# GpSimd's indirect DMAs sent in pairs, spaced by weight splitting or by waits on finished units

## What was changed

GpSimd's list is rewritten: no more than two indirect DMAs follow each other. Between the pairs stands either the splitting of weights, moved there, or a new step `spaced`, which waits until a given number of units is done (`PACE`). The gathers of the last group are spread over the pauses 0 to 4. The other engines' lists stay as they are.

```diff
--- before.py
+++ after.py
@@ -236,16 +236,20 @@
     146: "route_rest:3",
 }
 POOL_ORDER = {
-    0: "scatter:0 scatter:0 scatter:0 scatter:0 scatter:0 scatter:0 scatter:0 scatter:0 high_weights:0 scale:3 low_weights:0 "
-       "high_weights:1 scatter:1 scatter:1 scatter:1 scatter:1 scatter:1 scatter:1 scatter:1 scatter:1 scatter:1 scatter:1 scatter:1 "
-       "scatter:1 scatter:1 scatter:1 scatter:1 scatter:1 low_weights:1 high_weights:2 low_weights:2 high_weights:3 low_weights:3 "
-       "high_weights:4 scatter:2 scatter:2 scatter:2 low_weights:4 high_weights:5 scatter:2 scatter:2 scatter:2 low_weights:5 "
-       "high_weights:6 scatter:2 low_weights:6 high_weights:7 scatter:2 low_weights:7 high_weights:8 low_weights:8 gather:0 gather:0 "
-       "gather:0 gather:0 gather:0 gather:0 gather:0 gather:0 root_before:0 bias:0 gather:1 gather:1 gather:1 gather:1 gather:1 gather:1 "
-       "gather:1 gather:1 gather:2 root_behind:0 gather:2 gather:2 root_before:1 low_matched:0 gather:2 bias:1 gather:2 gather:2 "
-       "gather:2 gather:2 gather:3 gather:3 gather:3 root_before:2 gather:3",
-    2: "gather:3",
-    3: "gather:3 gather:3 gather:3 root_behind:1",
+    0: "scatter:0 scatter:0 scale:3 scatter:0 scatter:0 high_weights:0 low_weights:0 scatter:0 scatter:0 high_weights:1 "
+       "low_weights:1 scatter:0 scatter:0 high_weights:2 scatter:1 scatter:1 low_weights:2 high_weights:3 scatter:1 scatter:1 "
+       "low_weights:3 high_weights:4 scatter:1 scatter:1 low_weights:4 high_weights:5 scatter:1 scatter:1 low_weights:5 "
+       "high_weights:6 scatter:1 scatter:1 low_weights:6 high_weights:7 scatter:1 scatter:1 low_weights:7 high_weights:8 "
+       "scatter:1 scatter:1 low_weights:8 spaced:0 scatter:1 scatter:1 spaced:1 scatter:2 scatter:2 spaced:2 scatter:2 scatter:2 "
+       "spaced:3 scatter:2 scatter:2 spaced:4 scatter:2 scatter:2 spaced:5 gather:0 gather:0 spaced:6 gather:0 gather:0 spaced:7 "
+       "gather:0 gather:0 spaced:8 gather:0 gather:0 root_before:0 bias:0 spaced:9 gather:1 gather:1 spaced:10 gather:1 gather:1 "
+       "spaced:11 gather:1 gather:1 root_behind:0 spaced:12 gather:1 gather:1 root_before:1 low_matched:0 bias:1 spaced:13 "
+       "gather:2 gather:2 spaced:14 gather:2 gather:2 spaced:15 gather:2 gather:2 spaced:16 gather:2 gather:2 root_before:2 "
+       "gather:3 gather:3",
+    1: "gather:3",
+    2: "gather:3 gather:3",
+    3: "gather:3 root_behind:1",
+    4: "gather:3 gather:3",
     5: "bias:2",
     6: "root_before:3 low_matched:1",
     8: "bias:3",
@@ -254,6 +258,7 @@
     18: "root_behind:3",
     21: "low_matched:3",
 }
+PACE = (22, 24, 26, 28, 30, 32, 34, 36, 38, 53, 55, 57, 58, 60, 62, 64, 66)
 
 BANK_ORDER = {
     5: "turn:1 logits:1 turn:2 logits:2 token_scores:0 token_weights:0 sums:0 result:0 behind:0 routes:0 route_weights:0 token_scores:1 "
@@ -876,6 +881,10 @@
                 pool.indirect_dma_start(out=GY[:, gy_of(b), k, :], out_offset=None, in_=YS[s][:],
                                         in_offset=bass.IndirectOffsetOnAxis(ap=POS[s][:, k, i:i + 1], axis=0)).then_inc(gy_in[g % 2], 16)
 
+            def spaced(i):
+
+                pool.wait_ge(u_sem["mul"], PACE[i])
+
             def root(g, lo, moments, signal):
                 y, v, h, t, less_mean = (w[:, lo:lo + GB] for w in (grstd, p_a, p_b, p_c, p_d))
 
@@ -915,7 +924,7 @@
 
             pause = at_pauses(POOL_ORDER, {
                 "scale": token_scales, "high_weights": high_weights, "low_weights": low_weights, "scatter": scatter,
-                "gather": gather, "root_before": root_before, "bias": bias, "root_behind": root_behind, "low_matched": low_matched})
+                "gather": gather, "spaced": spaced, "root_before": root_before, "bias": bias, "root_behind": root_behind, "low_matched": low_matched})
 
             def low_tokens():
```

## The program it belongs to

```python
h2 = rmsnorm(X, norm2_w).reshape(B * S, d)
probs = jax.nn.softmax(h2 @ router_w, axis=-1)
topw, topi = jax.lax.top_k(probs, TOP_K)
topw = jax.nn.softmax(topw, axis=-1)
...
shared = swiglu(h2, sh_gate, sh_up, sh_down)
gate = jnp.einsum('td,edf->etf', h2, e_gate)
up = jnp.einsum('td,edf->etf', h2, e_up)
eout = jnp.einsum('etf,efd->etd', jax.nn.silu(gate) * up, e_down)
spec = jnp.einsum('etd,te->td', eout, combine)
return X + (shared + spec).reshape(B, S, d)
...
x = x + jnp.tanh(g_ffn[0]) * _L0_ffn_ref(_layernorm(x), ...)
x = x + jnp.tanh(g_xattn[1]) * _L1_xattn_ref(_layernorm(x), ctx_1024, ...)
x = x + jnp.tanh(g_ffn[1]) * _L1_ffn_ref(_layernorm(x), ...)
```

## Where the time went without the edit

| | |
|---|---|
| timed, median of 3 runs | 438.3 us (432.77 to 439.48) |
| span of the profiled execution | 474.4 us |
| busy TensorE (matmul) | 408.5 us, 86% |
| busy VectorE, ScalarE, GpSimd | 307.1, 259.6, 284.4 us |
| mean granted TensorE clock | 0.930 |
| 16 + 8 + 8 scatters (line 859), us each | 0.96 |
| 32 gathers (line 876), us each | 0.95 |

### One profiled run, no edit

How to read it: one execution, slowest core, us unless ns; L and a number is a source line. 1 busy time by engine, 2 the same in 40 slices (tenths; PEclk the granted TensorE clock), 3 DMA queues, 4 the chain that set the end, 5 groups by cost and what they waited for, 6 DMA issues and landing times.

```text
span 474.4 us, 10837 instructions
## 1 busy us (share of the span) xinstructions
PE 408.5 (86%) x3660; PEld 318.3 (67%) x3660; DVE 307.1 (65%) x881; ACT 259.6 (55%) x556; POOL 284.4 (60%) x538
## 2 busy tenths in 40 slices
PE   4868879999999967946997997789896999999996
PEld 3746556766677746735875786678684877887774
DVE  3655966888988844726632444276678695969664
ACT  1223455777777833514564587248667458374552
POOL 7795788777975355376287030737287644384552
PEclk9997987999999995976999899979999798999999
DMA  8900054000040003010533211102200000000000
GB/s 213 350 12 0 1 169 128 3 3 3 2 167 6 3 34 96 17 51 22 148 105 112 72 40 39 48 18 61 62 24 11 1 0 3 22 2 23 0 23 23
DMA packets 27229, 25.11 MB, mean 53 GB/s; under 512 B 2779, under 2 KB 24283, under 8 KB 26843
## 3 DMA queue, kind: packets, MB, share of 16 engines
q1 hardware_dynamic: 24840, 20.09, 13.6%
q0 software_dynamic: 2048, 4.20, 2.8%
q10 hardware_dynamic: 288, 0.14, 0.1%
HBM read 14.32 MB, written 10.09 MB: 51 GB/s over the span
## 4 chain that ended last, share of the span: by engine, by line
PE 60%; POOL 11%; DVE 9%; another core or an unknown queue 8%; issue 5%; ACT 3%; DMA 2%; POOLq 0%; SPq 0%; DVEq 0%; ACTq 0%
PE PS L2219 7%; PE PS L1960 4%; PE PS L2045 4%; PE PS L2206 4%; PE PS L2047 4%; PE PS L2046 4%; PE PS L1949 3%; PE PS L2099 3%; PE PS L2097 3%; PE PS L2098 3%; PE PS L1954 3%; PE PS L1994 3%; PE PS L1922 3%; PE PS L1937 2%
## 5 line engine op out<-in xcount | busy, mean ns | idle before, releaser
L931 POOL TENSOR_TENSOR HLO<-work,HHI 128x512 fp32r<-128x512 f32 x39 | 50.1, 1290 | 41.0 <-ACT HHI L1156 41.0
L1514 DVE TENSOR_TENSOR work<-PS,work 128x256 f32<-128x256 f32 x69 | 29.2, 423 | 47.3 <-ACT work L1112 33.6
L1112 ACT ACTIVATE work<-PS 128x256 f32<-128x256 f32 x69 | 26.4, 385 | 51.0 <-PE PS L2099 33.2
L2219 PE MATMUL PS<-W0D,work 128*128 (+1 forms) x276 | 46.3, 294 | 7.1 <-ACT work L1118 4.9
L876 POOL DMA_INDIRECT RAW<-YS,POS x32 | 30.7, 960 | 29.3 <-DMA YS<-YB 21.1
L1381 DVE TENSOR_REDUCE nmax<-PS 128x4 f32<-128x512 f32 x64 | 42.2, 683 | 9.4 <-PE PS L1922 9.2
L2219 PEld LDWEIGHTS PS<-W0D,work 128*128 128x128 f32 x276 | 39.6, 207 | 9.0 <-issue 8.1
L2206 PE MATMUL PS<-identf,work 128*128 128x128 f32 x138 | 28.9, 294 | 17.6 <-ACT work L1118 16.2
L988 ACT ACTIVATE EX<-PS 128x512 f32<-128x512 f32 x64 | 35.1, 604 | 13.1 <-PE PS L1937 12.9
L1163 ACT ACTIVATE work<-PS 128x512 f32<-128x512 f32 x40 | 23.9, 597 | 32.1 <-PE PS L2047 31.7
L2206 PEld LDWEIGHTS PS<-identf,work 128*128 128x128 f32 x138 | 18.8, 152 | 26.9 <-issue 17.8
(11 more groups left out here) (374 smaller groups left out, 1211.9 us busy)
## 6 DMA issues: line engine op xcount, KB each, us to landing
XB<-XS SPq DMA_DIRECT2D x11, 256.0 KB
YS<-YB SPq DMA_DIRECT2D x11, 256.0 KB
RAW<-in_first_gate_up_dram SPq DMA_DIRECT2D x1, 2304.0 KB, 12.5
XS<-XB SPq DMA_DIRECT2D x2, 960.0 KB, 5.4
W0D<-in_first_down_dram SPq DMA_DIRECT2D x1, 1152.0 KB, 14.8
X<-in_x_dram SPq DMA_DIRECT2D x4, 256.0 KB, 6.1
XS<-XB SPq DMA_DIRECT2D x1, 1024.0 KB, 6.9
out_dram<-X SPq DMA_DIRECT2D x3, 256.0 KB, 2.0
```

What stands on the lines that cost most here:

```text
L931: pool.tensor_tensor(HLO[k % LAG][:], HH[k % 2][:], HHI[k % LAG][:].bitcast(F32), ALU.subtract).then_inc(m_sem["lo"], 1)
L1514: dve.tensor_tensor(HMU[u % 3], PS[:, UNIT_BANKS[u % 3], F0:2 * F0], SGU[u % 2], ALU.mult).then_inc(u_sem["mul"], 1)
L2219: ins = pe.matmul(y, HTU[u % 2][:, c * P:(c + 1) * P], weights_of(u, W0D, 2 * D, c * D, D), start=(c == 0), stop=(c == 1))
```

## On the chip

The edit cost 8.5% of the run time.

| | before | changed |
|---|---|---|
| timed, median | 438.21 us (432.77 to 439.48) | 473.4 us (470.65 to 476.25) |
| ratio, 95% interval | | 1.0854 [1.0765, 1.0944] |
| span of the profiled execution | 474.4 us | 469.0 us (its own time: 470.95) |

By the medians the loss is 35.2 us, 8.0%; the ratio is formed over the fast runs of both kernels.

A forecast was written before the change was run, and what follows sets the result against it. The prediction took TensorE as the limit of the chain, left idle by stalls in long runs of indirect DMAs. It summed 438 - 15 (stalls removed) + 9 (late scatter) = 432 us, between 412 and 450.

The forecast's parts named there:

- the strongest other outcome: Whole kernel: stalls belong to the recording, only the late scatter counts, 438 + 9 = 447 us; slower by over 2%: 0.29.
- Step 1: Long runs of indirect DMAs: 23.8 us of idle TensorE; timed runs hold a third to two thirds, 10 to 20 us gain.
- Step 2: Second set's scatters: about 33 us instead of 20, last pair waits for 22 units; TensorE stalls 6 us, up to 12.
- Step 3: First set's scatters and token load: no stall named, no term in the sum.
- Step 4: Gathers of the results: their waits sit behind results that are late anyway and cost little; no size given.
- Step 5: TensorE's clock: about 0.7 in two old stalls, estimated at another 5 us of gain; no term behind new waits.

## Review

### Why the prediction was wrong

The prediction was 432 us (412 to 450), with faster by over 2% as the likeliest outcome; measured were 473.4. Its sum was 438 us, less 15 us for stalls removed, plus 9 us for a late scatter. With the stalls at nothing the sum gives 447, which the prediction named as the strongest other outcome; the other 26 us are costs that it left out (steps 3 to 5).

**Main cause.** The change makes GpSimd, which works through one list in order, issue the scatters and gathers that TensorE's chain needs later than before. The tokens are scattered in three sets and their results gathered in four groups, 0 to 3. With the scatters' new places alone (their order and the waits on finished units between them) the kernel took 457.3 us and with the gathers' alone 452.6, against 436.6 for the kernel before: 20.6 and 15.9 us, together the loss of 35.2 within the intervals. Most of it is the order: with all waits on finished units taken out the changed kernel still took 465.3 us, beside 437.2 for the kernel before. And with the gathers' pairs and waits on finished units kept for groups 0 and 1 beside the old scatters, but no scale or bias step moved ahead of gathers and the last group's gathers at their old places, it took 436.5 us: there the pairs and waits are harmless.

**Step 1, the stalls: failed, and it decided the direction.** The prediction read 23.8 us of idle TensorE in runs of indirect DMAs from a profile that spans 474.4 us, saw that the timed runs are 36 us shorter, and still gave them a third to two thirds of the stalls, for 15 us of gain. They have none. In an execution of 434.8 us TensorE works 20.43 of 21.10 us during sixteen scatters in a row. The gap of 36 us should have gone to the stalls entirely: the 474.4 us execution exceeds this one by 39.6 us, nearly all behind 165 us, of which 23.5 are idle TensorE and 16.1 are matmuls that take longer at a lower clock. The prediction had the idle time right and put the clock at 5 us; with 16 the stalls would have filled the gap and left none for the timed runs. A constant difference between a span and a time cannot account for it: the span lies 1.75 us below the time there (434.8 and 436.55) and 1.95 in the changed kernel (469.0 and 470.95). The Trainium skill (Runtime: NRT & Kernel Launch, "The ~15µs preamble/postamble breakdown") states that a profile's total time exceeds the reported execution time by about 6.2 us, the same for all kernels. The spans here, from first to last instruction, lie below the times instead, by 1.75 and 1.95 us; the runs agree only in that the difference hardly changes from kernel to kernel.

**Step 2, the second set's scatter: right in mechanism, in part by luck in size.** The prediction had the set's last pair of scatters wait for 22 finished units, just ahead of unit 23 that needs the tokens, and put the stall of TensorE at 6 to 12 us; it is 5.2 us. The pair is released at 220.66 us, the load goes out at 224.19 and TensorE goes on at 227.06; without the waits on finished units the stall is 1.8 us. The 16 scatters with the splits between them were put at about 33 us and take 33.5, but 3.77 of these are that wait, which the 33 didn't contain: without the waits they take 29.9 us (187.97 to 217.84).

**Step 3, the first set: missed.** The prediction named only the second set and put the first at nothing without a word. The first set's eight scatters now have a scale step and two splits between them, their load goes out at 189.07 us instead of 178.72, and TensorE waits 11.6 us for it, its longest wait behind 160 us. With those scatters put back in one run the kernel took 464.6 us, only 8.8 us less, since TensorE then came to the second set sooner and waited 11.2 us there in place of 5.2: there GpSimd's list up to the last scatter of that set is the bound.

**Step 4, "the gathers' waits cost little": true of the waits, wrong for the gathers.** Without any wait on finished units the kernel took 465.3 us, and TensorE's waits behind the gathers (5.5 and 11.3 us) were all there. The prediction looked at the new step and passed over the moved ones: a scale step now stands ahead of group 1's last two gathers, another scale step, a splitting step (`low_matched`) and the bias step ahead of all of group 2's, and the last group's are spread over two more pauses. VectorE waits three times for gathered rows, 18.4 us in all, in place of 5.1 in the kernel before:

```profile
DVE X L1635 <- DMA RAW<-YS,POS: 5.1, 3, 3.5
```

With the gathers' new places alone its three waits (6.38, 5.64 and 6.34 us) fall to groups 1, 2 and 3 and hold TensorE up for 5.4, 4.4 and 7.0 us.

**Step 5, the clock behind new waits: not in the sum.** The prediction counted the lower clock only as part of the gain. Behind 165 us the changed kernel's matmuls take 10.7 us longer than those of before (258.3 and 247.6 us busy), at a mean granted clock of 0.91 instead of 0.99. After the idle stretch of 11.6 us a 128x512 matmul takes 0.63 us, where one of the same line took 0.39 ahead of it; the granted clock is 0.51 there, the lower of the two levels, 1.2 GHz. The Trainium skill (TensorE: Matmul & The Clock Gate, "Part 1: The HAM clock gate") states that the clock gate has two states, half rate when idle and full rate when busy; the trace agrees, with 0.51 behind the idle stretch and 1.00 in long busy ones. Taken together the new waits are paid about 1.45 times: 23.5 us of idleness became 34.2 of time.

### What to carry to other kernels

Compare the span of the profiled execution with the timed runs before reading its stalls: where it is longer by the sum of the stalls, profile again, for a change that removes them may remove nothing. On an engine that works through one list in order, spacing one DMA delays every later one: follow the last transfer that a consumer needs to the time that it goes out, for each set of data, and count the steps moved ahead of it as well as the waits added. And where the bound sits in one engine's list, taking out a wait ahead of the list's end gives back only a part: here the first set's wait of 11.6 us went, and the second set's grew by 6.0.

### What the runs showed of the hardware

Long runs of indirect DMAs do not hold up the other engines in this kernel's executions that set the time. In the changed kernel without the waits on finished units ten scatters go out from 216.55 us on, with one gap of 1.0 us between the second and the third, and TensorE works 11.19 of 13.20 us around them at full clock, 1.8 us of the rest being the wait for the load:

```profile
216.50:229.70 13.20, 11.19 (x78) 9.41 (x79) 6.54 (x21) 7.11 (x19) 9.69 (x10) 1.00 0.53 171
```

The first profile of the kernel before nevertheless holds stalls of ScalarE and VectorE in such runs, released by something that the trace doesn't show (160 to 360 us):

```profile
ACT HHI L1106 <- remote: 16.6, 2, 9.2
DVE X L1589 <- remote: 7.7, 2, 6.3
```

Whether another recording brings them, and what they come from, stays open: none of the seven profiles taken later has a wait of that kind in this stretch, though every one of them holds a run of eight or more indirect DMAs.
